# A two-step graph layer: g = h U1_0 + R (h U1_1) in place of g = h U1_0 + (R h) U1_1

**Trace summary.** The page is one execution under the profiler, slowest core; times in us unless marked ns, Lnnn a source line. Parts: engine busy times, 40 slices in busy tenths (PEclk is TensorE's granted clock), DMA queues, the critical chain, the costliest instruction groups (busy, mean ns, idle before and its releaser), DMA issues.

```text
span 934.8 us, 10238 instructions
## 1 busy us (share of the span) xinstructions
PE 811.0 (87%) x3647; PEld 645.7 (69%) x3647; DVE 631.9 (68%) x1223; ACT 361.5 (39%) x536; POOL 124.3 (13%) x156
## 2 busy tenths in 40 slices
PE   2866899999988888979888997988788889999997
PEld 1644778887667777857665776666576667877785
DVE  6466999974748777326688778988889787750000
ACT  4654323323121212235788875024555543330000
POOL 2400100000000000000000000012566620003350
PEclk9985899999999999999999999999888899999999
DMA  8921556463420110347345764520113457836672
GB/s 289 297 61 46 213 199 248 179 233 119 153 75 29 46 46 24 100 150 250 121 146 191 250 241 170 185 66 23 47 58 119 149 163 259 290 122 244 241 264 98
DMA packets 72997, 144.99 MB, mean 155 GB/s; under 512 B 6458, under 2 KB 42526, under 8 KB 67680
## 3 DMA queue, kind: packets, MB, share of 16 engines
q1 hardware_dynamic: 72928, 144.18, 45.1%
HBM read 98.04 MB, written 46.13 MB: 154 GB/s over the span
## 4 chain that ended last, share of the span: by engine, by line
PE 52%; DVE 26%; ACT 13%; issue 4%; DMA 3%; DVEq 1%; POOL 1%; SPq 0%; ACTq 0%; POOLq 0%
PE ACC L1999 29%; ACT X L1066 7%; PE ACC L2017 7%; DVE cand L1572 4%; DVE X L1582 3%; PE BIG L2111 2%; PE ACC L1917 2%; PE BIG L1971 2%; DVE X L1600 2%; PE BIG L1983 2%; PE BIG L1934 2%; PE ACC L2203 2%; DVE E L1652 2%; DVE X L1416 2%; DVE PAN L1345 2%
## 5 line engine op out<-in xcount | busy, mean ns | idle before, releaser
L1999 PE MATMUL ACC<-XA,PAN 128*128 128x512 f32 (+3 forms) x1452 | 350.3, 400 | 13.8 <-issue 3.8
L1999 PEld LDWEIGHTS ACC<-XA,PAN 128*128 128x128 f32 (+3 forms) x1452 | 269.4, 188 | 80.7 <-issue 13.9
L1416 DVE SCALAR_TENSOR_TENSOR X<-E,state 128x1354 bf16<-128x1354 f32 (+1 forms) x75 | 118.9, 1630 | 0.1
L1066 ACT ACTIVATE X<-E,state 128x1354 bf16<-128x1354 f32 (+1 forms) x70 | 98.8, 1414 | 14.0 <-DVE state L1468 14.0
L1999 PE MATMUL ACC<-XB,PAN 128*128 128x512 f32 (+3 forms) x363 | 83.3, 390 | 0.5 <-DMA PAN<-panels_d 0.4
L1999 PEld LDWEIGHTS ACC<-XB,PAN 128*128 128x128 f32 (+3 forms) x363 | 66.5, 184 | 17.1 <-DMA PAN<-panels_d 1.3
L980 ACT CAST PAN<-BIG 128x1408 fp32r<-128x1408 f32 x33 | 43.9, 1330 | 75.1 <-PE BIG L1983 75.0
L2203 PE MATMUL ACC<-XB,PAN 128*128 128x512 f32 (+3 forms) x242 | 65.7, 432 | 0.0
L772 POOL TENSOR_TENSOR STG<-STG,AR 128x512 f32<-128x512 f32 x8 | 10.3, 1286 | 411.0 <-DMA STG<-in_x_dram 408.7
L2111 PE MATMUL BIG<-PAN,TR 128*128 128x512 f32 (+1 forms) x216 | 55.9, 422 | 9.6 <-DMA TR<-xat_d 3.3
L2203 PEld LDWEIGHTS ACC<-XB,PAN 128*128 128x128 f32 (+3 forms) x242 | 51.3, 212 | 13.0
(11 more groups left out here) (265 smaller groups left out, 1089.9 us busy)
## 6 DMA issues: line engine op xcount, KB each, us to landing
PAN<-panels_d SPq DMA_DIRECT2D x22, 1408.0 KB, 6.3
panels_d<-PAN SPq DMA_DIRECT2D x11, 1408.0 KB, 5.7
E<-panels_d SPq DMA_DIRECT2D x8, 1408.0 KB
AR<-in_adj_dram SPq DMA_DIRECT2D x10, 677.0 KB, 6.0
E<-in_adj_dram SPq DMA_DIRECT2D x10, 640.0 KB
ht_d<-XB SPq DMA_DIRECT2D x22, 256.0 KB, 3.6
XB<-ht_d SPq DMA_DIRECT2D x11, 512.0 KB, 4.6
xat_d<-XB SPq DMA_DIRECT2D x11, 512.0 KB, 3.5
```

Of the source, the lines that this page charges most:

```text
L1066: last = nc.scalar.activation(X[0:R, N + 8:2 * N + 8].bitcast(BF16)[:, o:o + N], Et(i), f, bias=minus_try[0:R, i:i + 1], accum_out=out_[0: ...
L1416: nc.vector.scalar_tensor_tensor(out=scratch(len(evaluated))[0:R, :], in0=Et(i), scalar=t_try[0:R, i:i + 1], in1=Et(i), op0=ALU.is_gt, op1 ...
L1999: last = nc.tensor.matmul(acc[0:R, :], pan(slot, ph)[0:c, k * P:k * P + R], nat(rhs, rh, k), start=(m == 0), stop=(m == n - 1))
```

**Timings so far.**

- device time, median of 3 runs: 938.17 us (937.84 to 938.58)
- profiled execution, its own time: 936.64 us
- profiled execution, span of the trace: 934.8 us
- TensorE (PE) matmul busy: 811.0 us, 87% of the span
- VectorE (DVE) busy: 631.9 us, 68%
- ScalarE (ACT) busy: 361.5 us, 39%
- GpSimd (POOL) busy: 124.3 us, 13%
- HBM read / written: 98.04 / 46.13 MB
- chain that ended last: PE 52%, DVE 26%, ACT 13%

**Computes.**

```python
h  = relu(layernorm(x))
S  = adj + I
R  = S / S.sum(axis=1)                      # N x N
Xf = Xa = h;  Z = 0
for s in range(2):
    A  = adj_from_feats(Xa, W1, W2, W3)     # top-p of softmax(Xa W1 W2 (Xa W3)^T)
    Xf = R @ Xf
    Xa = A @ Xa
    Z  = Z + Xf @ U1[s] + Xa @ U2[s]
Y  = h + Z                                  # R h U1_0 + R R h U1_1 = R g
x1 = x + layernorm(Y) * gamma + beta
out = x1 + normalized(adj) applied twice to relu(layernorm(x1)), symmetric, 0.5 * (adj + adj^T) + I
```

**Patch.**

`g_tile` goes away. `h1_tile` makes h U1_1 from the transposed halves of h, in front of the R product: four tiles in the first stage (`IN_TURNS = 4`) and seven after the logits. The product with R then multiplies these rows instead of h; its result isn't turned any more. `h0_tile` makes h U1_0, and VectorE sums both (`g_sum`). The low halves of U1 and of g are made by GpSimd. XA holds the halves of h U1_1, so the halves of h for the A product are made again from h's copy in HBM, in XB (`load_again`, `again_high_part`, `again_low_part`). XA and XB change roles in all later stages. The layer normalisation's statistics are placed in another order.

```diff
+        U1_0_PLACES = ((Q, 0), (Q, D), (PAN, 3 * HALF + 3 * D), (XB, 10 * D), (XB, 9 * D), (XB, 8 * D), (XB, 21 * D),
+                       (XB, 20 * D))
+        EARLY = NT - 3
+        IN_TURNS = 4
+        def h1_bank(i):
+            return BIG[i % 2][0:rows(i), 2 * D:3 * D] if i < IN_TURNS else ACC[i % 2][0:rows(i), :]
...
 # SyncE
-            for j, u in enumerate((u1_0, u1_1)):
-                sp.dma_start(u1_raw(j)..., u...).then_inc(u_loaded, 16)
+                if i == 5:
+                    sp.dma_start(raw_u1_1()..., u1_1_in...).then_inc(u_loaded, 16)
+                if i == 3:
+                    sp.wait_ge(wqk_low, 1)
+                    sp.dma_start(STG[:, :]..., u1_0...).then_inc(u1_0_loaded, 16)
+            def load_again(i, loaded):
+                sp.dma_start(nat(XB, 0, i).bitcast(F32), h_d[span(i), :]).then_inc(loaded, 16)
+            sp.wait_ge(h1_made, NT)
             load_ht(0)
             load_ht(1)
+            sp.wait_ge(h_stored, 16 * NT)
+            sp.wait_ge(logits_made, NT)
+            for i in range(EARLY):
+                load_again(i, again_loaded)
...
+            sp.wait_ge(h0_made, NT)
+            for i in range(EARLY, NT):
+                load_again(i, late_loaded)
 # GpSimd
-            for i in range(NT):
-                pool.wait_ge(h_high, i + 1)
-                nc.gpsimd.tensor_tensor(nat(XA, 1, i), xh(i), nat(XA, 0, i).bitcast(F32),
-                                        ALU.subtract).then_inc(h_low, 1)
+            pool.wait_ge(u1_high, 1)
+            nc.gpsimd.tensor_tensor(u1_1_half(1), raw_u1_1(), u1_1_half(0).bitcast(F32),
+                                    ALU.subtract).then_inc(u1_low, 1)
+            add_ones(0)
+            add_ones(1)
+            pool.wait_ge(u1_high, 2)
+            for k in range(KB):
+                last = nc.gpsimd.tensor_tensor(u1_0_place(1, k), raw_u1_0(k), u1_0_place(0, k).bitcast(F32), ALU.subtract)
+            last.then_inc(u1_low, 1)
+            for i in range(2, NT):
+                add_ones(i)
+                if i >= 3:
+                    again_low_part(i - 3)
+                    g_low_part(i - 3)
+            for i in range(NT - 3, NT):
+                g_low_part(i)
+                again_low_part(i)
 # ScalarE, first stage
-                    nc.scalar.copy(nat(XA, 0, i), xh(i)).then_inc(h_high, 1)
+                if i == 2:
+                    act.wait_ge(u_loaded, 16)
+                    nc.scalar.copy(u1_1_half(0), raw_u1_1()).then_inc(u1_high, 1)
+                if BT + 1 <= i <= BT + IN_TURNS:
+                    h1_high_part(i - BT - 1)
 # ScalarE, logits
-                if i in (1, 2):
-                    nc.scalar.copy(XB[:, 2 * j * HALF:(2 * j + 1) * HALF], u1_raw(j)).then_inc(u1_high, 1)
 # ScalarE, R stage
+            for i in range(IN_TURNS, IN_TURNS + 2):
+                h1_high_part(i)
             row_sum(0)
-            panel_high_part(0)
             act.wait_ge(spread_in, 1)
             nc.scalar.activation(spreads, spreads, ACT.Sqrt).then_inc(spread_out, 1)
+            panel_high_part(0)
+            for i in range(IN_TURNS + 2, NT):
+                h1_high_part(i)
             for i in range(NT):
                 if i + 1 < NT:
                     row_sum(i + 1)
                     panel_high_part(i + 1)
-                if i >= 1:
-                    t_high_part(NT + i - 1)
+                if i == 0:
+                    u1_0_high_part()
                 act.wait_ge(rR_made, i + 1)
-                product_out(i, rR)
+                r_product_out(i)
                 if i >= 1:
                     g_high_part(i - 1)
+                if i < EARLY:
+                    again_high_part(i)
 # VectorE, logits
             for i in range(NT):
                 row_max(0, i)
-                if i in (2, 3):
-                    nc.vector.tensor_tensor(XB[:, o + HALF:o + 2 * HALF], u1_raw(j),
-                                            XB[:, o:o + HALF].bitcast(F32), ALU.subtract).then_inc(u1_low, 1)
 # VectorE, R stage
+            def g_sum(i):
+                dve.wait_ge(product_read, i + 1)
+                dve.wait_ge(h0_made, i + 1)
+                nc.vector.tensor_tensor(gst(1, i), ACC[1][0:rows(i), :], gst(1, i), ALU.add).then_inc(g_summed, 1)
             def rg1_step(i):
-                if 0 <= i - 2 < NT:
-                    g_low_part(i - 2)
                 if 0 <= i + 1 < NT:
                     row_scale(i + 1)
                     column_sum(i + 1)
                     panel_low_part(i + 1)
                 if 0 <= i - 1 < NT:
-                    t_low_part(NT + i - 1)
+                    g_sum(i - 1)
+            h1_low_part(IN_TURNS)
             guess_spreads()
+            h1_low_part(IN_TURNS + 1)
             row_scale(0)
+            panel_low_part(0)
             column_sum(0)
-            panel_low_part(0)
-            PER_STEP = 5
+            h1_low_part(IN_TURNS + 2)
+            H1_AFTER = {0: IN_TURNS + 3, 1: IN_TURNS + 4, 2: IN_TURNS + 5, 3: IN_TURNS + 6}
+            STEPS = (3, 6, 11, 15, 20, 25, 29)
             def between0(n):
-                if n % PER_STEP == 0:
-                    rg1_step(n // PER_STEP)
+                if n in H1_AFTER:
+                    h1_low_part(H1_AFTER[n])
+                if n in STEPS:
+                    rg1_step(STEPS.index(n))
 # TensorE, first stage
+            def h1_tile(i):
+                pe.wait_ge(t_low, i + 1)
+                pe.wait_ge(u1_low, 1)
+                if i >= 2:
+                    pe.wait_ge(h1_low, i - 1)
...
+                for th, uh in PASSES:
+                    for k in range(KB):
+                        last = nc.tensor.matmul(h1_bank(i), ht_block(i, th, k), u1_1(uh, k), start=(m == 0),
+                                                stop=(m == 3 * KB - 1))
+                last.then_inc(h1_made, 1)
                 turn_tile(i, xh(i), i)
-                if i >= BT and i % BT == 1:
+                if i >= BT and i % BT == 0:
                     project_batch(i // BT - 1)
+                if BT <= i < BT + IN_TURNS:
+                    h1_tile(i - BT)
 # TensorE, R stage
+            for i in range(IN_TURNS, IN_TURNS + 2):
+                h1_tile(i)
             panel_of_adj(0)
+            for i in range(IN_TURNS + 2, NT):
+                h1_tile(i)
+            pe.wait_ge(h1_low, NT)
             for i in range(NT):
                 if i + 1 < NT:
                     panel_of_adj(i + 1)
                 pe.wait_ge(panel_high, i + 1)
                 pe.wait_ge(panel_low, i + 1)
                 if i >= 1:
                     pe.wait_ge(product_read, i)
-                    graph_product(i, i % 2, XA, ACC[0], blocks=(0, NT // 2 + 1))
-                    turn_product(NT + i - 1, i - 1)
-                graph_product(i, i % 2, XA, ACC[0], blocks=(NT // 2 + 1 if i else 0, NT)).then_inc(product_made, 1)
-                if i >= 1:
-                    g_tile(i - 1)
+                graph_product(i, i % 2, h1, ACC[0], blocks=(0, NT // 2 + 1))
+                if i == NT - 1:
+                    h0_tile(i)
+                graph_product(i, i % 2, h1, ACC[0], blocks=(NT // 2 + 1, NT)).then_inc(product_made, 1)
+                if i < NT - 1:
+                    h0_tile(i)
...
             panel_of_weights(NT)
-            g_tile(NT - 1)
-                graph_product(i, (NT + i) % 2, XA, ACC[0]).then_inc(product_made, 1)
+                graph_product(i, (NT + i) % 2, h_again, ACC[0],
+                              ready=None if i else again_ready).then_inc(product_made, 1)
```

More of the change, by code:

```diff
@@ L58, with gnn_kernel @@
 CLIP = 0.1
-def gnn_kernel(nc, x, adj, w1, w2, w3, u1_0, u1_1, u2_0, u2_1, gamma, beta, out):
+def gnn_kernel(nc, x, adj, w1, w2, w3, u1_0, u1_1_in, u2_0, u2_1, gamma, beta, out):
     N, D = x.shape
@@ L172, in nat, with u1_1_half, u1_1, u1_0_place @@
             return buf[0:rows(i), o:o + D]
-        def u1(j, half, k):
-            o = (2 * j + half) * HALF + k * D
-            return XB[:, o:o + D]
+        def u1_1_half(half):
+            return PAN[:, 4 * NW - HALF:4 * NW] if half else TR[:, 0:HALF]
+        def u1_1(half, k):
+            return u1_1_half(half)[:, k * D:(k + 1) * D]
+        U1_0_PLACES = ((Q, 0), (Q, D), (PAN, 3 * HALF + 3 * D), (XB, 10 * D), (XB, 9 * D), (XB, 8 * D), (XB, 21 * D),
+                       (XB, 20 * D))
+        EARLY = NT - 3
+        def u1_0_place(half, k):
+            buf, o = U1_0_PLACES[half * KB + k]
+            return buf[:, o:o + D]
+        def raw_u1_0(k):
+            return STG[:, k * D:(k + 1) * D]
+        def h1(half, i):
+            return nat(XA, half, i)
+        def h_again(half, i):
+            return nat(XB, 1 - half, i)
+        def g_rows(half, i):
+            return nat(XB, half, i)
+        def v_rows(half, i):
+            return nat(XA, half, i)
+        def w_rows(half, i):
+            return nat(XB, half, i)
+        def y1_rows(half, i):
+            return nat(XA, half, i)
```

(156 more changed lines are left out.)

168 lines of the change are left out of this document (78 added, 90 removed).

**Forecast.** TensorE was taken as the limit from about 118 to 264 us, VectorE nearly as full. R stage -24, first stage +5, logits -3, VectorE and h's halves +3 gave -19 us: 919 us, range 909 to 931 us.

**Outcome.** The edit cost 1.0% of the run time.

The kernel after the change takes 947.1 us (median of 4 runs, 945.27 to 948.33) where the kernel before took 938.0 us beside it: 1.0104 times the time, 95% interval 1.0077 to 1.0131. The forecast was 919 us.

The account below looks back on a forecast made before the run.

Parts of the forecast that it names:

- A tile of the R stage shrinks from 14.77 to 11.57 us: R stage, TensorE: each tile loses 4 turns (0.44 us) and 12 of 24 weight-product matmuls (2.76 us), leaving about 11.57 us.
- The R stage gains about 24 us: About 118 to 264 us: 35 us saved over eleven tiles, 19 us returning behind the logits, 8 of them in TensorE's wait.
- VectorE's work hardly falls, it becomes the limit in parts; 3 us off: Search: VectorE's work hardly falls and limits parts; 3 us taken off for that and for making h's halves again.
- The four early tiles cost 5 us of their 11: First stage: four more tiles bring 11 us of matmuls, 5 us counted as longer since TensorE is busy 26.16 of 50 us.
- The logits gain 3 us: Logits: two 2.29 us subtractions of the U1 halves move from VectorE to GpSimd, worth about 3 us.
- The way to the other side: Full VectorE holds the search's length, first stage grows 11 us, ending near 944 us; slower by over 0.2% given 0.08.

**Why the prediction was wrong.**

The main cause of the slowdown: the change gave GpSimd 22 new subtractions of 128 x 512, 13 of them in the stretch in which VectorE searches almost without a pause (with four for U1_0), and such a subtraction blocks the evaluation or small step of VectorE that it meets. VectorE needed 105.3 us for the search's 158 instructions instead of 90.1 us. With the 22 subtractions cut to 8 columns the kernel took 935.9 us instead of 947.1 us, below the 938.6 us of the kernel before; with 22 such subtractions, read by nothing, added to the kernel before, it took 954.4 us, 12.8 us of VectorE's busy time coming from the 16 that fell in the search.

Point by point:

- *A tile of the R stage shrinks from 14.77 to 11.57 us.* Right: 7.55 + 2.80 + 1.20 = 11.55 us.
- *The R stage gains about 24 us.* Wrong: that took TensorE as the limit of the whole stage. From the first row maximum of the logits to the fourth `choose`, where the R products are done, it was 215.9 us instead of 218.5 us, so 2.6 us were gained, with the 3 us that the logits were to give. The saving came out only behind the search: 56.4 us from the search's end to the fourth `choose`, after 80.9 us. In the search of the kernel before VectorE was busy for 90.1 of 94.0 us, so at most 3.9 us could be won there without taking work from VectorE. Even in a run with those 22 subtractions, the ones for U1's halves and most of the early tiles left out, the whole stretch was 205.9 us, 12.6 us less, where 27 us were forecast.
- *VectorE's work hardly falls, it becomes the limit in parts; 3 us off.* This is the step that failed. The count of its instructions was nearly right (two less in all; the low halves of the four early tiles were left out of it), their duration was not: the sum has no price for the work that GpSimd gets beside VectorE, and gives no reason for that. It came back to VectorE as 15.3 us of busy time in the search, and VectorE waited 6.5 us more besides (5.3 of its 10.4 us of waits came at the third panel, by the trace behind GpSimd's four subtractions for U1_0). The trace of the kernel before had the sign: GpSimd's additions on the diagonal, all of one size, took 0.41 to 0.46 us at some places and 0.79 to 1.77 us at others, 1.47 us at 106.2 us, among evaluations, one of which took 1.77 instead of 1.62 us there.
- *The four early tiles cost 5 us of their 11.* The stage lost 10.5 us, but not for the reason given. With the four tiles cut to one matmul each, the first row maximum came only 0.8 us earlier: 8 of their 11 us lay beside other waits, for the normalisation above all, and a lower granted clock (0.83 instead of 1.00 from 28 to 48 us) took back most of the rest. With the low halves of U1 cut out, it came 5.1 us earlier: a GpSimd subtraction of 4.63 us and two additions behind it had held one tiny VectorE step for 3.49 us.
- *The logits gain 3 us.* Right in size: from the first row maximum to the end of the last exponential it was 30.7 us after 34.4 us. In part that is luck: TensorE's mean granted clock was 0.82 in this stretch, 0.62 in the kernel before, and with the same subtractions gone but the clock at 0.68 (in two of the runs) it was 32.3 and 32.5 us. New work behind it, three low halves of h U1_1 among it, took the gain up again: to the first evaluation it was 43.8 us after 43.7 us.
- *The way to the other side: VectorE holds the search at its old length, the first stage grows by 11 us, the end is near 944 us.* The right place, and the first stage did grow by 10.5 us, though not by the four tiles; but the search got 21.8 us longer, not equal, and 24.5 us came back behind it. That the number is near the measured 947.1 us is luck (with the forecast's 3 us for the logits its terms give 946 us).

With three parts left out at once (the 22 subtractions of h and g, those for the halves of U1, and all but one matmul of each early tile) the kernel took 930.4 us, still 11 us above the forecast. There VectorE's busy time in the search was back at 90.2 us, but it waited 12.1 us where the kernel before waited 3.9: 6.5 us of it at the third panel, whose rows of adj SyncE loads only behind its wait for all h U1_1 tiles and ten other loads (issued at 117.6 us instead of 94.1 us). So by the trace up to 8 us of the miss are VectorE's waits in the search; no run tried another order of that queue. What the rest is stays open, and so does the time with the subtractions on VectorE: moved there as they stood they delayed the store of g and, behind it in the same queue, tile after tile's load, and the kernel took 986 us. VectorE's busy time in the search was 98.5 us there, 6.8 us less than with the subtractions on GpSimd.

The Trainium skill, page "SBUF — State Buffer", section "SBUF: two separate sides", says that a VectorE instruction with two SBUF inputs and a GpSimd instruction that reads SBUF lock each other out of a shared pair of ports: whoever starts first keeps it for the whole instruction while the other fully blocks. The traces agree: 1.63 us became 2.72 us, and 1.30 us became 2.62 us. The same page of the Trainium skill, section "Who interferes with whom", also says that a VectorE instruction with at most one SBUF input, outside the two-port modes, doesn't contend; here a MAX8 that ran from 233.33 us beside a GpSimd subtraction from 233.56 us took 1.57 us as always. The CAST of 11 columns that took 1.25 instead of 0.16 us has one SBUF input too; whether it ran in a two-port mode no trace shows.

**What to carry to other kernels.**

Work given to an idle GpSimd isn't free while VectorE is full: price each GpSimd operation with two SBUF operands at up to its own length for the VectorE instruction that meets it (1.0 us of 1.3 us for an evaluation here, 0.8 to 0.9 us for each subtraction in the search), and look for it first in the durations, since the same instruction with two clusters of durations (1.6 and 2.7 us) is blocked, and no list of waits names that. When two engines are both nearly full in a stage (here TensorE for 93.2 and VectorE for 90.1 of 94.0 us), what is taken from one alone can shorten the stage only down to the other's work. An operation moved to another engine also moves in every in-order queue that waits for it, as the store of g and the load behind it did here.

**What the runs showed of the hardware.**

- A GpSimd subtraction of 128 x 512 took 1.29 us alone and 2.6 us beside VectorE's evaluations, which went from 1.63 to 2.6 us; 16 of them added 12.8 us to VectorE's busy time in the search of the kernel before.
- A VectorE step of 128 x 4 values took 3.49 us instead of 0.17 us beside one GpSimd subtraction of 128 x 2048 (4.63 us) and two additions of 128 x 128 right behind it (0.90 us for both): it ended with the last of them, small as it is. Of the instructions with one SBUF input a MAX8 wasn't held (1.57 us), a CAST was (1.25 instead of 0.16 us).
- With 44 matmuls less in the first stage, the two projections behind them got slower, 7.29 instead of 5.75 us and 6.57 instead of 5.43 us; the mean granted clock of those stretches was 0.83 and 0.78 instead of 1.00 and 0.88, with 0.50 (1.2 GHz) from 42 to 48 us.
